# GpSimd's one-time constants split over three fronts, and folded products in another PSUM bank

## The chip, the cores and the metric

The kernel runs on one core of one Trainium2 chip. The metric is the device time of one execution in microseconds. Before the change three timed runs gave 3811.62, 3811.1 and 3802.32 us, a median of 3811.1. One more execution was profiled.

The core has five engines with a queue each, in program order: PE (TensorE, matmuls; its weight loads are listed as PEld), DVE (VectorE), ACT (ScalarE), POOL (GpSimd) and SP (SyncE, which here only issues DMAs). They are tied together by semaphores alone.

## The reference

The input x has 16 batches of 512 tokens with 128 features. It goes through six blocks, each with a residual:

```
x = x + 0.5 * moe8(layernorm(x))               # 8 experts, top 2, relu      "ffn"
x = x + causal_attention(layernorm(x))         # one head of 128             "attn0"
x = x + 0.5 * moe8(layernorm(x))               #                             "ffn"
x = x + 0.5 * L1(layernorm(x))                 #                             "pre", "heads", "moe"
x = x + linear_attention(layernorm(x))         # (Q K^T V) P, no softmax     "linear"
x = x + 0.5 * L1(layernorm(x))                 #                             "pre", "heads", "moe"
L1(y): y = y + gqa16(rmsnorm(y, g1)); y + moe4(rmsnorm(y, g2))
```

gqa16 is causal attention with rotary embedding, 16 query heads of 8 features over 4 key heads. moe4 has 4 experts, top 2, a hidden size of 384 and silu(h1) * h3. In the linear block the products Wk Wq^T and Wv P don't depend on x.

## The kernel before

A batch stays in SBUF through all six blocks. Two streams (s = 0 and 1) work on two batches at a time, and each engine's program is the two streams' stages interleaved tick by tick by `weave` (L427), which goes by fixed weights per tick; so the order of each engine's queue is fixed when the program is built. `walk` (L441) builds it: first a lead-in in which stream 1 alone runs ffn, attn0, ffn and pre on its first batch; then `fold()` on PE and ACT; then eight turns, of which the middle six are a hardware loop.

Each block opens with a *front*: DVE takes statistics of the four 128x128 tiles and writes `sums` (L1156 to L1171), POOL raises them to the power -0.5 into `roots` (L1058) and signals `rstd_ready`, DVE normalises the four tiles (L1180), PE transposes them (L577), and ACT copies the result from PSUM to `xT` (L883).

In an ffn block DVE then ranks the experts for the router (`largest`, L1195 to L1208, called twice: twelve small steps from L1203 on, each waiting for the one before) and writes the weights `wroute` (L1226). Only then does it add the experts' outputs to X (L1241, four steps per expert, one operand in PSUM and one in SBUF), and PE's third expert output waits for the first of these to free its bank (L627).

POOL also makes constants once, in `set_up` (L1039), behind its part of the very first front. In order: the fills of Vp; the three mark tiles (`marks`, L1013) and the copies that spread them over the upper 64 partitions of Qs, Kd and Ks of both streams (L1037); a wait for the DMA loads; causalb; and the gains multiplied into mproj, gate and w13 (w1 and w3 of the four experts). Its last instruction raises `const_ready`. PE waits for that in the first attn0 (L650), and SP ahead of everything that it issues after the loads (L494). The helper `own` (L1004) puts a wait for the instruction just issued behind it, so that the next one on POOL begins when it is done.

What the constants are for: causalb in attn0; mproj in pre; the marks in Qs, Kd and Ks and the ones in Vp in heads; gate and w13 in moe.

`fold` on PE (L583) multiplies WkT with WqT and WvT with Wp into banks 0 and 1 and waits for `fold_ready`, which ACT raises when it has copied both to SBUF (AT and C, L873 to L877). AT and C are used in linear alone. Bank 0 is also where the warming matmuls (`keep_warm`, L589) of stream 0's first front write.

Of the kernel before, what the change touches and what calls it, by code (L numbers as in the profile page):

```python
# [7 lines left out]
ALU = mybir.AluOpType  # L8
ACT = mybir.ActivationFunctionType
# [3 lines left out]
P = 128  # L13
# [57 lines left out]
def macaron_kernel(nc, ins, out):  # L71
    x_dram = ins["x"]
    B, S, D = x_dram.shape
    T = S // P
# [4 lines left out]
    H, KV = 16, 4  # L79
# [23 lines left out]
    S0, S1, Y0, Y1 = (0, 4), (1, 5), (2, 6), (3, 7)  # L103
# [80 lines left out]
    with ExitStack() as ctx:  # L184
# [11 lines left out]
        def once(name):  # L196
            return Rises(ctx.enter_context(nc.semaphore(name)), 1)

        bank = ctx.enter_context(nc.psum_tensor("bank", [P, 8, 512], F32))
# [4 lines left out]
        causal = sb("causal", [P, P])  # L204
# [20 lines left out]
        C = sb("C", [P, P])  # L225
# [94 lines left out]
        ffn_loaded = once("ffn_loaded")  # L320
        warm_ready = once("warm_ready")
        const_ready = once("const_ready")
        fold_pe = once("fold_pe")
        fold_ready = once("fold_ready")
        x_loaded = rises("x_loaded", 16)
# [96 lines left out]
        def idle(ticks):  # L422

            for _ in range(ticks):
                yield
# [59 lines left out]
        @block.sync  # L485
        def _(sp):
            sp.dma_start(Xin[1][:, :, :], x_v[1]).then_inc(x_loaded[1].sem, 16)
            sp.dma_start(ident[:, :], ins["ident"]).then_inc(ident_loaded.sem, 16)
            for dst, src in ffn_loads:
                sp.dma_start(dst, src).then_inc(ffn_loaded.sem, 16)  # L490
            for dst, src in loads:
                sp.dma_start(dst, src).then_inc(loaded.sem, 16)
            sp.dma_start(Xin[0][:, :, :], x_v[0]).then_inc(x_loaded[0].sem, 16)
            sp.wait_ge(const_ready.sem, 1)  # L494

            def ffn(n, f, s, batch):
                yield from idle(FFN)

            def attn0(n, f, s):
                yield from idle(ATTN0)  # L500

            def linear(n, f, s):
                yield from idle(LINEAR)

            def moe(n, f, s, batch, load):
                if load is not None:

                    sp.wait_ge(y_used[s].sem, y_used[s].at(n, T))
                    sp.dma_start(Xin[s][:, :, :], x_v[load.times(2, s)]).then_inc(x_loaded[s].sem, 16)
                yield from idle(MOE - 1)  # L510
                if batch is not None:

                    sp.wait_ge(down_used[s].sem, down_used[s].at(n, NE1 * T))
                    sp.dma_start(out_v[batch.times(2, s)], X[s][:, :, :]).then_inc(x_free[s].sem, 16)
                yield

            def pre(n, f, s):
                yield from idle(FRONT)

                sp.wait_ge(proj_ready[s].sem, proj_ready[s].at(n, 1))  # L520
                sp.dma_start(Qs[s][MAXROW:MAXROW + PART, :, :], Qs[s][CLEAR:CLEAR + PART, :, :])\
                    .then_inc(stacked[s].sem, 16)
                yield
                yield
                readies = (part0_ready, part1_ready, part2_ready)

                def queries(a):

                    sp.wait_ge(readies[a][s].sem, readies[a][s].at(n, 1))
                    sp.dma_start(Qs[s][a * HD:(a + 1) * HD, :, :], q_part[s][:, a, :]).then_inc(q_stacked[s].sem, 16)  # L530

                def keys(a):

                    sp.wait_ge(readies[a][s].sem, readies[a][s].at(n, 2))
                    for c in range(PART):
                        r = (a * PART + c) * HD
                        sp.dma_start(Ks[s][r:r + HD, :, :], k_part[s][:, a, :]).then_inc(k_stacked[s].sem, 16)

                def blocks(heads, signal):

                    for c in range(1, PART):
                        sp.dma_start(Qs[s][c * QROWS:(c + 1) * QROWS, heads, :], Qs[s][0:QROWS, heads, :])\
                            .then_inc(signal[s].sem, 16)

                queries(0)
                keys(0)
                yield
                yield
                queries(1)
                queries(2)  # L550
                keys(1)
                yield
                keys(2)
                sp.wait_ge(q_stacked[s].sem, q_stacked[s].at(n, PART * 16))
                blocks(slice(0, REP), stacked)
                sp.wait_ge(k_stacked[s].sem, k_stacked[s].at(n, PART * PART * 16))
                sp.dma_start(Kd[s][0:ROWS, 0:1, :], Ks[s][0:ROWS, 0:1, :]).then_inc(stacked[s].sem, 16)
                sp.dma_start(Kd[s][0:ROWS, 1:, :], Ks[s][0:ROWS, 1:, :]).then_inc(rest_stacked[s].sem, 16)
                blocks(slice(REP, H), rest_stacked)
                yield  # L560

            def heads(n, s):
                yield from idle(HEADS)

            walk(ffn, attn0, linear, moe, pre, heads, sp)
            for stream in range(2):
                sp.wait_ge(x_free[stream].sem, 16 * TURNS)
# [3 lines left out]
        def _(pe):  # L571
# [10 lines left out]

            def fold():  # L583

                mm(bank[:, 0, 0:P], WkT[:, :], WqT[:, :], start=True, stop=True)
                mm(bank[:, 1, 0:P], WvT[:, :], Wp[:, :], start=True, stop=True).then_inc(fold_pe.sem, 1)
                pe.wait_ge(fold_ready.sem, 2)

            def keep_warm(b, count):  # L589

# [13 lines left out]
            def ffn(n, f, s, batch):  # L604
                yield from front(f, s, XN[s], S0[s], WARM["ffn"])
                if f.is_zeroth():
                    pe.wait_ge(ffn_loaded.sem, 16 * len(ffn_loads))
                x = xT[s][:, :]
                for e in range(NE0 + 1):
                    if e == 0:  # L610
# [259 lines left out]
        def _(act):  # L870
            A = nc.scalar.activation

            def fold():  # L873

                act.wait_ge(fold_pe.sem, 1)
                A(AT[:, :], bank[:, 0, 0:P], ACT.Copy).then_inc(fold_ready.sem, 1)
                A(C[:, :], bank[:, 1, 0:P], ACT.Copy).then_inc(fold_ready.sem, 1)  # L877

            def front(f, s):
                yield  # L880
# [119 lines left out]
        def _(pool):  # L1000
# [3 lines left out]
            def own(i):  # L1004

                pool_own.rise(pool, i)
                pool.nop(nofuse=True)
# [5 lines left out]
            def marks():  # L1013
# [10 lines left out]
                for i in (2, 1, 0):  # L1024
# [6 lines left out]
                                    base=CLEAR - 1, pattern=[[0, P]], channel_multiplier=-1))  # L1031
                own(G.affine_select(out=ones_rows[:, :], in_=ones_rows[:, :], compare_op=ALU.is_ge, fill=1.0,
                                    base=-MARK, pattern=[[0, P]], channel_multiplier=1))
                for dst, mark, n in ((Qs, q_mark, H * T), (Kd, k_mark, KV * T), (Ks, ones_rows, KV * T)):
                    for stream in range(2):
                        v = dst[stream][64:P, :, :].rearrange("p h (t q) -> p (h t) q", t=T)
                        own(G.tensor_copy(v, mark[64:P, :].unsqueeze(1).to_broadcast([P - 64, n, P])))  # L1037

            def set_up():  # L1039

                for stream in range(2):
                    own(G.memset(Vp[stream][:, :, :, :], 0.0))
                    for b in range(2):
                        own(G.memset(Vp[stream][:, :, b::2, DEN + b:DEN + b + 1], 1.0))
                marks()
                pool.wait_ge(loaded.sem, 16 * len(loads))
                pool.nop(nofuse=True)
                G.tensor_copy(causalb[:, :], causal[:, :])
                G.tensor_scalar(mproj[:, :], mproj[:, :], gain[:, 0:1], None, ALU.mult)
                G.tensor_scalar(gate[:, :], gate[:, :], gain[:, 1:2], None, ALU.mult)  # L1050
                G.tensor_scalar(w13[:, :, :, :], w13[:, :, :, :], gain[:, 1:2], None, ALU.mult)\
                    .then_inc(const_ready.sem, 1)

            def front(f, s, layer, root):

                wait(sums_ready[s], f, 1)
                kinds = slice(0 if layer else 1, 2 if root else 1)
                G.tensor_tensor(roots[s][:, kinds, :], sums[s][:, kinds, :], minus_half[:, kinds, :], ALU.pow)\  # L1058
                    .then_inc(rstd_ready[s].sem, 1)
                yield  # L1060
                yield
                yield

            def ffn(n, f, s, batch):
                yield from front(f, s, True, False)
                if s == 1 and f.is_zeroth():
                    set_up()
                yield from idle(FFN - FRONT)

            def attn0(n, f, s):  # L1070
                yield from front(f, s, True, False)
                yield from idle(ATTN0 - FRONT)

            def linear(n, f, s):
# [63 lines left out]
        def _(dve):  # L1138
            V_ = nc.vector

            def own(i):

                dve_own.rise(dve, i)
# [212 lines left out]
            def pre(n, f, s):  # L1356
# [21 lines left out]
                for c, (rope, part, rest) in enumerate(qk):  # L1378
# [3 lines left out]
                    if c == 0:  # L1382
                        yield
                dve.wait_ge(proj_ready[s].sem, proj_ready[s].at(n, 3))
                v = bank[:, Y1[s], 0:T * HK].rearrange("p (t v d) -> p t v d", t=T, v=KV)
                for b in range(2):
                    i = V_.tensor_copy(Vp[s][:, :, b::2, b * HD:(b + 1) * HD], v[:, :, b::2, :])
# [94 lines left out]
```

## Time and profile before

| | us |
|---|---|
| timed runs | 3811.62, 3811.1, 3802.32 (median 3811.1) |
| profiled execution, its own time | 3806.99 |
| its span, first to last instruction | 3805.1 |
| busy: PE, DVE, ACT, POOL | 3319.7, 2606.3, 1670.3, 1268.6 |
| lead-in: first instruction of heads on PE | 119.98 |

The profile gives for each engine what it did when, for how long, and what ended the idle time before an instruction. Busy shares are means over the whole span. The change concerns the first 120 us of 3805, where stream 1 runs alone, so the views of that stretch tell more than the totals.

### The profile page before, as it was taken

What the parts mean: (1) busy time and instruction counts of PE and PEld (TensorE: products, weight loads), DVE (VectorE), ACT (ScalarE), POOL (GpSimd) and SP (SyncE); (2) the same over time, 40 slices, a digit from 0 to 9 for tenths busy, and PEclk for the clock granted to TensorE, in tenths of its full rate; (3) what the DMA queues carried; (4) which work ended last, traced back from release to release, by engine and by line L of the source; (5) the groups of instructions that cost most, each with busy time, mean ns of one, the idle gap of its engine ahead of it and who ended that gap; (6) DMA issues with size and microseconds to landing.
All of it is one profiled execution on the core that took longest, in us unless ns stands there. A gap on an engine that the chain in (4) does not pass through costs nothing.

```text
span 3805.1 us, 72572 instructions
## 1 busy us (share of the span) xinstructions
PE 3319.7 (87%) x21293; PEld 1989.2 (52%) x21508; DVE 2606.3 (68%) x7331; ACT 1670.3 (44%) x3059; POOL 1268.6 (33%) x2337
## 2 busy tenths in 40 slices
PE   6788898889898998989989899897988979889897
PEld 4454555455554555545555455554555545555454
DVE  4676766757677576775767757777667675677764
ACT  2436344354443543445435444354443444434534
POOL 4224332343223432234322343233422334233333
PEclk8899999999999999999999999999999999999998
DMA  2110100101101011020110201101001010010110
GB/s 58 23 24 21 23 7 21 42 2 24 27 2 43 2 24 26 2 43 2 24 26 3 43 1 24 26 7 38 6 19 27 19 26 12 13 23 20 21 23 4
DMA packets 62097, 78.06 MB, mean 21 GB/s; under 512 B 8264, under 2 KB 55888, under 8 KB 60048
## 3 DMA queue, kind: packets, MB, share of 16 engines
q1 hardware_dynamic: 59760, 71.55, 8.8%
q8 instruction: 186, 3.05, 0.3%
q14 instruction: 231, 1.89, 0.2%
q10 hardware_dynamic: 1920, 1.57, 0.1%
HBM read 9.13 MB, written 4.19 MB: 4 GB/s over the span
## 4 chain that ended last, share of the span: by engine, by line
PE 61%; DVE 21%; issue 8%; POOL 4%; ACT 4%; DMA 1%; ACTq 1%; DVEq 1%; POOLq 0%; SPq 0%
PE bank L739 8%; PE bank L835 7%; PE bank L733 7%; DVE nmax L1401 6%; PE bank L751 6%; PE bank L821 5%; PE bank L619 5%; PE bank L629 5%; PE bank L783 3%; PE bank L577 3%; DVE stats L1156 2%; PE bank L784 2%; DVE work L1342 1%; POOL roots L1058 1%; ACT work L988 1%
## 5 line engine op out<-in xcount | busy, mean ns | idle before, releaser
L1401 DVE TENSOR_REDUCE nmax<-bank 128x1 f32<-128x512 f32 (+3 forms) x1408 | 841.5, 636 | 242.3 <-PE bank L784 228.7
L988 ACT ACTIVATE work<-bank 128x512 f32<-128x512 f32 x1280 | 727.1, 601 | 491.1 <-PE bank L821 363.1
L1124 POOL TENSOR_SCALAR_AFFINE_SELECT work<-work 128x256 f32<-128x256 f32 (+1 forms) x1280 | 468.9, 370 | 1032.5 <-ACT work L988 1018.9
L1089 POOL TENSOR_TENSOR work<-work 128x512 f32<-128x512 f32 x384 | 513.3, 1340 | 673.3 <-DVE work L1342 528.1
L821 PE MATMUL bank<-Qs,Ks 128*128 128x256 bf16 (+3 forms) x1928 | 429.6, 300 | 97.9 <-DVE nmax L1401 85.5
L1342 DVE SCALAR_TENSOR_TENSOR work<-work,bank 128x512 f32<-128x512 f32 x384 | 262.7, 684 | 320.9 <-PE bank L739 302.0
L751 PEld LDWEIGHTS bank<-w,work 128*128 128x128 f32 x3072 | 391.3, 191 | 152.4 <-issue 126.8
L783 PE MATMUL bank<-Ks,Qs 128*128 128x128 bf16 (+2 forms) x1536 | 389.5, 287 | 89.4 <-DVE nmax L1401 62.6
L733 PE MATMUL bank<-xT,w 128*128 128x512 f32 x768 | 414.6, 622 | 17.8 <-ACT work L947 14.8
L944 ACT ACTIVATE work<-bank 128x512 f32<-128x512 f32 x384 | 228.4, 595 | 448.2 <-PE bank L733 447.7
L739 PE MATMUL bank<-xT,w 128*128 128x512 f32 x768 | 405.3, 610 | 22.2 <-DVE work L1342 22.1
L751 PE MATMUL bank<-w,work 128*128 128x128 f32 x3072 | 404.6, 276 | 12.8 <-POOL work L1089 11.5
L835 PE MATMUL bank<-work,Vp 128*32 128x512 f32 (+3 forms) x4096 | 362.5, 449 | 31.2 <-POOL work L1124 31.2
L784 PE MATMUL bank<-Kd,Qs 128*128 128x128 bf16 x2048 | 360.6, 226 | 5.9 <-DVE nmax L1401 5.1
L1058 POOL TENSOR_TENSOR roots<-sums,minus_half 128x4 f32<-128x4 f32 (+1 forms) x128 | 149.4, 1167 | 546.1 <-DVE sums L1169 230.8
L892 ACT ACTIVATE work<-bank,b 128x512 f32<-128x512 f32 x256 | 176.0, 688 | 313.7 <-PE bank L619 311.1
L783 PEld LDWEIGHTS bank<-Ks,Qs 128*128 128x128 bf16 x1536 | 154.2, 102 | 289.1 <-DVE nmax L1401 115.8
L629 PEld LDWEIGHTS bank<-W,work 128*128 128x128 f32 x2048 | 261.9, 193 | 79.4 <-issue 58.0
L821 PEld LDWEIGHTS bank<-Qs,Ks 128*128 128x128 bf16 x2048 | 165.3, 98 | 260.3 <-DVE nmax L1401 134.4
L1241 DVE SCALAR_TENSOR_TENSOR X<-bank,wroute,X 128x128 f32<-128x128 f32 x960 | 266.8, 342 | 29.5 <-PE bank L629 20.1
L619 PE MATMUL bank<-xT,W 128*128 128x512 f32 x512 | 282.7, 636 | 0.4
L629 PE MATMUL bank<-W,work 128*128 128x128 f32 x2048 | 277.5, 279 | 5.3 <-DVE X L1241 3.7
(161 smaller groups left out, 4134.6 us busy)
## 6 DMA issues: line engine op xcount, KB each, us to landing
Qs<-Qs SPq DMA_DIRECT2D x64, 288.0 KB
Qs<-q_part SPq DMA_DIRECT2D x96, 128.0 KB
Ks<-k_part SPq DMA_DIRECT2D x288, 32.0 KB
Kd<-Ks SPq DMA_DIRECT2D x32, 216.0 KB
Qs<-Qs SPq DMA_DIRECT2D x64, 96.0 KB
Xin<-in_x SPq DMA_DIRECT2D x16, 256.0 KB, 5.5
out_x<-X SPq DMA_DIRECT2D x16, 256.0 KB, 2.3
w<-in_w SPq DMA_DIRECT2D x3, 768.0 KB, 6.2
```

The costliest lines, as they stand in the source:

```text
L619: mm(bank[:, S0[s] + e % 2, :], W1[:, e, :], x, start=True, stop=True).then_inc(z_ready[s].sem, 1)
L629: i = mm(bank[:, (Y1, Y0)[d % 2][s], t * P:(t + 1) * P], hT[s][:, d % 2, t * P:(t + 1) * P], W2[:, d, :], start=True, stop=True)
L733: mm(bank[:, S0[s], :], w13[:, 0, e, c * P:(c + 1) * P], x, start=True, stop=True)\
L739: mm(bank[:, S1[s], :], w13[:, 1, e, c * P:(c + 1) * P], x, start=True, stop=True)\
L751: i = mm(bank[:, (Y1, Y0)[e % 2][s], t * P:(t + 1) * P], gT[s][:, u % GR, t * P:(t + 1) * P], w2[:, e, c, :], start=(c == 0 and t == 0), s ...
L783: mm(bank[:, b, c * w:c * w + t * P], q, Ks[s][:, g, 0:t * P], start=True, stop=True)
L821: i = mm(bank[:, b, col:col + (T - q0) * P], Ks[s][:, g, kt * P:(kt + 1) * P], Qs[s][:, g * REP + j, q0 * P:], start=True, stop=True)
L835: i = mm(bank[32 * j:32 * j + 32, AV[s], q0 * P:], Vp[s][:, kt, g, :], E[s][:, (g * TU + u) % RING, col:col + (T - q0) * P], start=(kt == ...
L988: A(E[s][:, m % RING, :], bank[:, ring_bank(("t", (g, u)), s), :], ACT.Exp, scale=float(HD) ** -0.5).then_inc(e_ready[s].sem, 1)
L1089: G.tensor_tensor(gT[s][:, u % GR, :], upT[s][:, u % 2, :], h1T[s][:, u % 2, :], ALU.mult)\
L1124: G.affine_select(out=v, in_=v, compare_op=ALU.is_ge, fill=0.0, base=0, pattern=pat, channel_multiplier=-1).then_inc(e_masked[s].sem, 1)
L1401: V_.tensor_reduce(nmax[s][:, g % 2, heads[0]:heads[0] + c, t], src, AX_X, ALU.max, negate=True).then_inc(mx_used[s].sem, 1)
```

## The change

POOL's `set_up` is split in three. `set_up_first` stays behind the first front (ffn) and holds the marks, their copies into Qs, causalb and mproj; it raises `const_ready`. `set_up_keys` stands behind the second front (attn0) and holds the copies into Kd and Ks and the fills of Vp. `set_up_weights` stands behind the third front (the second ffn) and holds gate and w13; it raises a new semaphore, `marks_ready`. The last two begin with a wait for that front's own `rstd_ready`. SP's wait ahead of its later issues is now for `marks_ready`, and DVE waits for it once, ahead of its first copy into Vp in pre.

The folded products go to two halves of one bank, Y1[0] (bank 3), instead of banks 0 and 1, and PE's wait for `fold_ready` moves from behind the products into stream 0's first ffn, behind its front.

```diff
-            sp.wait_ge(const_ready.sem, 1)
+            sp.wait_ge(marks_ready.sem, 1)
...
-                mm(bank[:, 0, 0:P], WkT[:, :], WqT[:, :], start=True, stop=True)
-                mm(bank[:, 1, 0:P], WvT[:, :], Wp[:, :], start=True, stop=True).then_inc(fold_pe.sem, 1)
-                pe.wait_ge(fold_ready.sem, 2)
+                mm(bank[:, Y1[0], 0:P], WkT[:, :], WqT[:, :], start=True, stop=True)
+                mm(bank[:, Y1[0], P:2 * P], WvT[:, :], Wp[:, :], start=True, stop=True).then_inc(fold_pe.sem, 1)
...
+                if s == 0 and f.is_zeroth():
+                    pe.wait_ge(fold_ready.sem, 2)
...
-                A(AT[:, :], bank[:, 0, 0:P], ACT.Copy).then_inc(fold_ready.sem, 1)
-                A(C[:, :], bank[:, 1, 0:P], ACT.Copy).then_inc(fold_ready.sem, 1)
+                A(AT[:, :], bank[:, Y1[0], 0:P], ACT.Copy).then_inc(fold_ready.sem, 1)
+                A(C[:, :], bank[:, Y1[0], P:2 * P], ACT.Copy).then_inc(fold_ready.sem, 1)
...
-                for dst, mark, n in ((Qs, q_mark, H * T), (Kd, k_mark, KV * T), (Ks, ones_rows, KV * T)):
-                    for stream in range(2):
-                        v = dst[stream][64:P, :, :].rearrange("p h (t q) -> p (h t) q", t=T)
-                        own(G.tensor_copy(v, mark[64:P, :].unsqueeze(1).to_broadcast([P - 64, n, P])))
-
-            def set_up():
-
+                spread(Qs, q_mark, H * T)
+
+            def spread(dst, mark, n):
+
+                for stream in range(2):
+                    v = dst[stream][64:P, :, :].rearrange("p h (t q) -> p (h t) q", t=T)
+                    own(G.tensor_copy(v, mark[64:P, :].unsqueeze(1).to_broadcast([P - 64, n, P])))
+
+            def set_up_first():
+
+                marks()
+                pool.wait_ge(loaded.sem, 16 * len(loads))
+                pool.nop(nofuse=True)
+                G.tensor_copy(causalb[:, :], causal[:, :])
+                G.tensor_scalar(mproj[:, :], mproj[:, :], gain[:, 0:1], None, ALU.mult)\
+                    .then_inc(const_ready.sem, 1)
+
+            def set_up_keys(f):
+
+                wait(rstd_ready[1], f, 1)
+                spread(Kd, k_mark, KV * T)
+                spread(Ks, ones_rows, KV * T)
                 for stream in range(2):
                     own(G.memset(Vp[stream][:, :, :, :], 0.0))
                     for b in range(2):
                         own(G.memset(Vp[stream][:, :, b::2, DEN + b:DEN + b + 1], 1.0))
-                marks()
-                pool.wait_ge(loaded.sem, 16 * len(loads))
-                pool.nop(nofuse=True)
-                G.tensor_copy(causalb[:, :], causal[:, :])
-                G.tensor_scalar(mproj[:, :], mproj[:, :], gain[:, 0:1], None, ALU.mult)
-                G.tensor_scalar(gate[:, :], gate[:, :], gain[:, 1:2], None, ALU.mult)
+
+            def set_up_weights(f):
+
+                wait(rstd_ready[1], f, 1)
+                own(G.tensor_scalar(gate[:, :], gate[:, :], gain[:, 1:2], None, ALU.mult))
                 G.tensor_scalar(w13[:, :, :, :], w13[:, :, :, :], gain[:, 1:2], None, ALU.mult)\
-                    .then_inc(const_ready.sem, 1)
+                    .then_inc(marks_ready.sem, 1)
...
                 if s == 1 and f.is_zeroth():
-                    set_up()
+                    set_up_first()
+                if s == 1 and isinstance(f.turn, int) and f.turn * f.step + f.first == 2:
+                    set_up_weights(f)
...
             def attn0(n, f, s):
                 yield from front(f, s, True, False)
+                if s == 1 and n.is_zeroth():
+                    set_up_keys(f)
...
                 dve.wait_ge(proj_ready[s].sem, proj_ready[s].at(n, 3))
+                if s == 1 and n.is_zeroth():
+                    dve.wait_ge(marks_ready.sem, 1)
```

## Rows read from the trace of the kernel before

**Rows 1.** Chain of waits, 12 to 52 us: start us, us, what.

```profile
38.72 7.86 issue
46.58 1.05 POOL roots L1058
47.65 1.13 DVE XN L1180 x4
```

**Rows 2.** Timeline of POOL: start us, us, instruction, shapes, how many [idle before].

```profile
6.74 0.53 POOL L1042 MEMSET Vp<- 128x512 f32 x1
8.99 0.20 POOL L1021 MEMSET q_mark<- 128x128 f32 x1
14.73 7.01 POOL L1037 CAST Qs<-q_mark 64x8192 bf16<-64x8192 f32 x1
29.02 3.92 POOL L1037 CAST Kd<-k_mark 64x2048 bf16<-64x2048 f32 x2
37.18 0.29 POOL L1048 CAST causalb<-causal 128x128 bf16<-128x128 f32 x1 [0.19 <-POOL Ks L1037]
37.45 0.85 POOL L1049 TENSOR_SCALAR mproj<-mproj,gain 128x224 f32<-128x224 f32 x1
38.30 0.29 POOL L1050 TENSOR_SCALAR gate<-gate,gain 128x4 f32<-128x4 f32 x1
38.57 8.03 POOL L1051 TENSOR_SCALAR w<-w,gain 128x3072 f32<-128x3072 f32 x1
66.47 1.01 POOL L1058 TENSOR_TENSOR roots<-sums,minus_half 128x4 f32<-128x4 f32 x1 [18.85 <-DVE sums L1164]
```

**Rows 3.** Timeline of DVE, 0 to 136 us, same columns.

```profile
12.38 0.19 DVE L1203 TENSOR_TENSOR tie<-score,top 128x32 f32<-128x32 f32 x1
...
14.67 0.19 DVE L1208 TENSOR_TENSOR hot<-hot 128x32 f32<-128x32 f32 x1
14.89 6.89 DVE L1226 SCALAR_TENSOR_TENSOR wroute<-hot,score 128x32 f32<-128x32 f32 x1
21.82 1.13 DVE L1241 SCALAR_TENSOR_TENSOR X<-bank,wroute,Xin 128x128 f32<-128x128 f32 x4
...
38.50 0.17 DVE L1164 TENSOR_SCALAR sums<-mv 128x4 f32<-128x4 f32 x1
...
72.84 0.19 DVE L1203 TENSOR_TENSOR tie<-score,top 128x32 f32<-128x32 f32 x1
...
77.79 1.12 DVE L1241 SCALAR_TENSOR_TENSOR X<-bank,wroute,X 128x128 f32<-128x128 f32 x4 [2.29 <-PE bank L629]
```

**Rows 4.** Timeline of all engines, two short stretches, DVE and POOL.

```profile
224.10 1.26 POOL L1089 TENSOR_TENSOR work<-work 128x512 f32<-128x512 f32 x1
224.15 1.30 DVE L1180 TENSOR_SCALAR XR<-X,mv,roots 128x128 f32<-128x128 f32 x1
...
487.52 0.41 POOL L1124 TENSOR_SCALAR_AFFINE_SELECT work<-work 128x256 f32<-128x256 f32 x1 [0.65 <-ACT work L988]
...
487.56 0.45 DVE L1180 TENSOR_SCALAR XN<-X,mv,roots 128x128 f32<-128x128 f32 x1
```

**Rows 5.** Two lines by source: durations ns, min/median/max, first and last start.

```profile
L1180 DVE TENSOR_SCALAR XN<-X,mv,roots x320: 329/339/558, 47.7 to 3673.0; 128x128 f32<-128x128 f32 x160
...
L1037 POOL CAST Kd<-k_mark x2: 1894/1894/1894, 29.0 to 31.0; 64x2048 bf16<-64x2048 f32 x2
```

**Rows 6.** Windows: length, busy us of each engine, PE's granted clock, DMA share, GB/s.

```profile
27.20:30.60 3.40, 3.40 (x22) 2.44 (x21) 2.26 (x8) 1.27 (x3) 3.27 (x2) 1.00 0.00 0
...
67.38:77.62 10.24, 8.25 (x25) 5.74 (x26) 3.78 (x18) 1.97 (x3) 0.09 (x1) 0.50 0.00 0
```

**Rows 7.** Timeline of PE around the fold; then SP's longest wait.

```profile
108.80 2.32 PE L592 MATMUL bank<-zeros,identb 128*128 128x512 bf16 x5 [2.70 <-ACT C L877]
119.98 0.48 PE L783 MATMUL bank<-Ks,Qs 128*128 128x384 bf16 x1 [8.87 <-issue]
...
SPq L520 <- PE bank L761: 80.6, 1, 80.6
```

More of the change, by code:

```diff
@@ L322, in macaron_kernel @@
         const_ready = once("const_ready")
+        marks_ready = once("marks_ready")
         fold_pe = once("fold_pe")
```

## The prediction

> **What bounds the kernel now.** I read the page first for the whole: TensorE is busy 87% of a 3805.1 us span, but the diff touches only what runs once, ahead of the loop. So the next view was the chain of waits over the first 52 us. There GpSimd (POOL) owns the path without a break from its first mark to 47.6 us. The last stretch of that is the scaling of w13, 7.86 us marked "issue" because nothing is waited for, then the roots of the second front, then DVE's four normalisations [rows 1]. DVE had its sums for that front at 38.50 + 0.17 = 38.67 [rows 3], and POOL took them up at 46.58, when w13 was done: 38.57 + 8.03 = 46.60 [rows 2]. So 7.9 us are lost, and all later work of the lead-in (one stream alone, every engine in program order) shifts with them. That is the most the change could win.
>
> The second thing to see is in DVE's timeline. The step that ends the ranking of the experts, wroute (L1226), takes 6.89 us, where its neighbours of the same size take 0.19 [rows 3]. It began at 14.89, just behind POOL's first copy of marks into Qs (14.73, 7.01 long), and ended at 21.78, when that copy ended at 21.74 [rows 2]. While the second copy ran, from 21.87 on, the X steps behind it took their usual 1.13 for four [rows 3]. Two more places show the same: a normalisation of 1.30 us that ends 0.09 behind a 1.26 us POOL product, and one of 0.45 that ends 0.08 behind a POOL select that had come into the middle of its series [rows 4]; a normalisation has a median of 0.34 [rows 5]. So two kinds of DVE step, those with two operands in SBUF and the normalisation (L1180), stand still while POOL reads SBUF; the X steps, with one operand in PSUM, do not. A DVE step that began 0.06 ahead of POOL (14.67 against 14.73) went through at its 0.19.
>
> The Trainium skill says of this, in "SBUF — State Buffer", section "Who interferes with whom", that the port pair of the two engines is an exclusive lock: whoever starts first holds it for the whole instruction, and tensor_scalar on DVE can take the pair too. The rows agree; by that rule the pieces moved behind the fronts land on just those instructions that can be held.
>
> **The change part by part.** The profiled execution took 3806.99 us for its span of 3805.1; the sum is made against that. The median shown, 3811.1, is 4.1 above it, and the four executions (3811.62, 3811.1, 3802.32, 3806.99) have a mean of 3808.0.
>
> *First part (marks, Qs, mproj, behind front 1).* The Vp fills leave: q_mark starts at 6.74 instead of 8.99, 2.25 earlier [rows 2], so the first Qs copy runs from 12.48 to 19.49 and the second, 0.13 later, from 19.62 to 26.63. (The gap of 0.13 is 3.92 - 2 x 1.894 of the Kd pair [rows 2, 5].) The ranking is a chain of twelve DVE steps 0.23 apart from L1203 at 12.38 to wroute at 14.89 [rows 3]. Before, eleven of them were done when the copies began. Now the first is on its way (0.10 ahead) and the second, L1204 at 12.61, is held to 19.5. Then the reduce L1205, which reads one operand, takes 0.23, so L1206 comes at 19.8, after the second copy has begun at 19.62, and is held to 26.7. Next are causalb at 26.63 + 0.20 = 26.83 and mproj at 27.1 to 27.95 (37.18, 37.45 and 0.85 before [rows 2]); L1200 slips in, L1203 at 27.16 is held to 28.0, and five steps are left: wroute ends at 28.0 + 5 x 0.23 = 29.1 instead of 21.78. The waiting for the loads costs 0 to 0.6: the DMA engines are silent from 27.2 [rows 6]; I take 0. Everything of the first FFN hangs on wroute, so the sums come 7.3 later, at 46.0, the roots start 0.15 behind, and the normalisation 1.05 behind that: 47.2 instead of 47.65. Nearly the whole gain is spent: **-0.45 us**. If the ranking were held by one copy only (to 19.5, as it was to 21.7), the gain would be the 7.8 in full; that is the bound below.
>
> *Second part (Kd, Ks, Vp, behind front 2).* With R the end of the roots, DVE's four normalisations start at R + 0.03, 0.26 apart (1.13 for four [rows 1]). POOL waits for the same signal and starts the first Kd copy at R + 0.13. The first normalisation is ahead; the second, due at R + 0.29, is held to R + 2.02; the third goes in the gap; the second Kd copy starts at R + 2.15 and holds the fourth, due at R + 2.28, to R + 4.04. The series ends at R + 4.12 instead of R + 1.15: **+3.0 us**. From below 0 (POOL arrives after the series), from above +5 (one more copy of 1.894 and its gap gets in). I take 3.0. The Ks copies and fills end about R + 10.6, under the attention, whose larger DVE steps read PSUM; POOL is next needed for the third front, some 19 us behind R (66.47 - 47.62 before).
>
> *Third part (gate, w13, behind front 3).* R is the end of the roots (66.47 + 1.01 before [rows 2]). gate starts at R + 0.13 and lasts 0.29, w13 starts 0.13 later at R + 0.55 and lasts 8.03 [rows 2]. The normalisations are due at R + 0.03, 0.29, 0.55 and 0.81: the fourth surely meets w13, the third may; either way the series ends about R + 8.7 to 8.9 instead of R + 1.15: **+7.5 us**, with nothing else to do meanwhile. No row has a POOL TENSOR_SCALAR beside a DVE step that can be held. The nearest rows are the copy and the product, which hold DVE throughout [rows 2 to 4], so the price lies between 0 and 7.8, and I take 7.5. When w13 ends, the ranking, 5.4 behind the roots (72.84 - 67.48), is free of it.
>
> The same section of the Trainium skill counts every GpSimd instruction that reads SBUF, whatever its operation; by it the price is the 7.5.
>
> *Fold and waits.* The two products still take their time; the wait behind them goes, so the five warming matmuls that waited 2.70 us for the copy of C [rows 7] run earlier. Behind them TensorE waits for the stacked rows anyway until 119.98, 8.87 idle; the 2.7 become idle there: 0. The granted clock is at 0.50, the 1.2 GHz level, around such pauses (the stretch 67.38 to 77.62 [rows 6]); that bounds what a longer or differently placed pause does in the three fronts together at about -2 to +3; I take 0. The new wait for fold_ready stands some 15 us behind the copies, and behind it only that FFN. SP's wait for marks_ready ends at about 79, and its next issue waits until 101 anyway (80.6 us of idle on L520 [rows 7]); DVE's stands at the copy into Vp near 109: both 0, and both still covered when w13 lands 10 later.
>
> Sum: -0.45 + 3.0 + 7.5 = **+10 us**, 3817 on the profiled execution, and 3808.0 + 10 = **3818** on the mean of the four; that is 7 above the median, 0.18%.
>
> **Rivals.** (a) *w13 misses the normalisations*: POOL takes at least 0.26 us longer to its start than I count. Then w13 runs from about R + 1.2 to R + 9.2 and catches the ranking at R + 5.4: eleven steps of 0.23 remain, and X starts at R + 11.8 instead of 77.79 - 67.48 = R + 10.3 [rows 2, 3]: +1.5 for +7.5, and the sum is +4: 3812. Against it: the select of rows 4 came into a running series and held the next step at once. (b) *Faster*: the long wroute is not the port, or the ranking gets between the copies. The place that decides is the second normalisation: at 39.9 (38.67 + 0.15 + 1.05) the gain is 7.8, and if the two later parts hold nothing either, 3800. For it: the chain of waits shows POOL and not DVE as the path before 47 us. Against it: 1.30 and 0.45 us in places far apart with the same ends [rows 4]. (c) *Worse*: the second part holds the series once more (+2) and TensorE's clock comes back later after the longer pauses (+2 to +3): +14 or 15, 3822 to 3824. For it: the low stretch of 10.24 us behind front 3 [rows 6] was longer than the pause. Against it: two of the three pauses replace others. (d) *Nothing changes*: the port holds the first part as counted, and both later parts fall beside the normalisations, giving -0.45 + 1.5: 3809.
>
> **How the numbers follow.** Forecast 0.64, (a) 0.12, (b) 0.07, (c) 0.12, (d) 0.05. Executions of the same kernel lie 3802 to 3812, so a measurement can tell about 0.3%, 11.4 us, from no change. The forecast's own range is 3811 to 3824 (its +7 to +13 and the scatter of a median). With (a), (c) and most of (d) the range is 3806 to 3827, leaving out (b) and the tails of the others. Slower by over 0.3%, above 3822.5, takes some 0.2 of the forecast's chance and most of (c): 0.23. Faster, under 3799.7, is half of (b) and a little scatter: 0.05. Within 0.3%: 0.72.
>
> **What would show it.** In the changed kernel: L1204 and L1206 of the first FFN near 7 us each, the second front's normalisation starting near 47; then a series of L1180 of about 4 us with Kd copies in it; then one L1180 of about 8 us under w13 (L1051's successor), with the third ranking undisturbed; and the stacked wait of the heads about 10 later than 119.98. I am wrong if the second normalisation starts before 45, if the third series is 1.1 long, or if a ranking step is held in the second FFN.

## The result and the profile after

The changed kernel takes 3818.53 us (median of 22 runs, 3808.91 to 3827.02) against 3810.72 for the kernel before (22 runs, 3794.92 to 3817.23). The ratio is 1.0025, with a 95% interval of 1.0018 to 1.0033: some 9.5 us slower (7 to 13; the medians differ by 7.81), just inside what was called no change. The profiled execution has a span of 3818.4 us against 3805.1.

Runs of one kernel scatter by some 20 us, so the place to look is the lead-in, which ends with the first matmul of heads on TensorE. It scatters too, but by 1 to 2 us: up to the second normalisation the changed kernel and e1, e2, e6, e7 and e8 below have the same code, and it comes at 45.87 to 47.37 in their profiles. The start of heads was 119.98 [rows 7]. This is the same row after (timeline of PE: start us, us, instruction, what ended the idle time):

```profile
129.79 0.48 PE L785 MATMUL bank<-Ks,Qs 128*128 128x384 bf16 x1 [11.75 <-DMA Kd<-Ks]
```

The lead-in is 9.81 us longer. What lies behind it took 3688.6 us in this execution (3818.4 - 129.79) against 3685.1 before; in the experiments below, which leave that code alone but for the wait on the fold, it takes 3680.8 to 3695.7. So the other 3.5 us of the span lie within the scatter.

Where the 9.81 us are, in DVE's timeline after (columns as in [rows 3]; the normalisation is now L1200, wroute L1246):

```profile
12.89 6.67 DVE L1226 TENSOR_TENSOR hot<-tie,top 128x32 f32<-128x32 f32 x1
...
20.04 6.67 DVE L1223 TENSOR_TENSOR tie<-score,top 128x32 f32<-128x32 f32 x1
...
27.69 0.19 DVE L1246 SCALAR_TENSOR_TENSOR wroute<-hot,score 128x32 f32<-128x32 f32 x1
27.92 1.13 DVE L1261 SCALAR_TENSOR_TENSOR X<-bank,wroute,Xin 128x128 f32<-128x128 f32 x4
...
44.66 0.17 DVE L1184 TENSOR_SCALAR sums<-mv 128x4 f32<-128x4 f32 x1
46.06 4.27 DVE L1200 TENSOR_SCALAR XN<-X,mv,roots 128x128 f32<-128x128 f32 x4 [1.23 <-POOL roots L1074]
...
69.69 8.84 DVE L1200 TENSOR_SCALAR XN<-X,mv,roots 128x128 f32<-128x128 f32 x4 [1.19 <-POOL roots L1074]
```

Three of these normalisations by themselves, from narrower windows of the same timeline (the second and fourth of the second front, the fourth of the third):

```profile
46.32 1.92 DVE L1200 TENSOR_SCALAR XN<-X,mv,roots 128x128 f32<-128x128 f32 x1
48.42 1.91 DVE L1200 TENSOR_SCALAR XN<-X,mv,roots 128x128 f32<-128x128 f32 x1
70.46 8.07 DVE L1200 TENSOR_SCALAR XN<-X,mv,roots 128x128 f32<-128x128 f32 x1
```

And POOL's timeline beside it:

```profile
12.48 14.18 POOL L1042 CAST Qs<-q_mark 64x8192 bf16<-64x8192 f32 x2
...
27.13 0.89 POOL L1050 TENSOR_SCALAR mproj<-mproj,gain 128x224 f32<-128x224 f32 x1
...
46.16 4.08 POOL L1042 CAST Kd<-k_mark 64x2048 bf16<-64x2048 f32 x2
...
69.82 0.38 POOL L1066 TENSOR_SCALAR gate<-gate,gain 128x4 f32<-128x4 f32 x1 [0.17 <-POOL roots L1074]
70.37 8.07 POOL L1067 TENSOR_SCALAR w<-w,gain 128x3072 f32<-128x3072 f32 x1 [0.17 <-POOL gate L1066]
```

Two steps of the first ranking last 6.67 us, and end at 19.56 and 26.71, with POOL's two Qs copies (19.5 and 26.66). Before, one step was held so, and the ranking was over by 21.78 [rows 3]; now wroute ends at 27.88. The series of four normalisations, 1.13 before [rows 1], takes 4.27 beside the Kd copies and 8.84 beside w13, and ends 0.09 behind w13 (78.53 against 78.44). The chain of waits after shows who has the path now; before, this stretch was POOL's:

```profile
12.89 6.68 DVE hot L1226
...
20.04 6.67 DVE tie L1223
```

### The profile page after: what moved, and what is told of

It reads as the page before. It is cut to its first block, busy times and chain, and to the rows that moved or that the text cites. A ratio compares the mean times of both kernels' runs of the same rounds, so it can differ in the third digit from the quotient of the medians.

```text
span 3818.4 us, 72576 instructions
## 1 busy us (share of the span) xinstructions
PE 3321.0 (87%) x21293; PEld 1988.6 (52%) x21508; DVE 2621.9 (69%) x7331; ACT 1669.5 (44%) x3059; POOL 1264.7 (33%) x2337
## 4 chain that ended last, share of the span: by engine, by line
PE 60%; DVE 22%; issue 8%; ACT 4%; POOL 3%; DMA 1%; ACTq 1%; DVEq 1%; POOLq 0%; SPq 0%
PE bank L741 7%; PE bank L837 7%; PE bank L735 7%; DVE nmax L1423 7%; PE bank L753 6%; PE bank L823 5%; PE bank L621 5%; PE bank L631 4%; PE bank L785 3%; PE bank L578 3%; DVE stats L1176 2%; PE bank L786 2%; DVE work L1362 1%; ACT work L990 1%; POOL roots L1074 1%
```

## The experiments

Two theories stood against each other. *Port*: DVE's two-operand steps and its normalisations stand still while POOL works in SBUF, and the change has put POOL's long pieces on them. *Pause*: the time went to TensorE's low clock behind longer pauses and to more waits on POOL, and the long DVE steps are where it shows. The ratios are to runs of the kernel before on the same chip. In the diffs the argument lists that pass the batch (n, nth) on are left out.

| kernel | heads start, us | median, us | before, us | ratio (95%) |
|---|---|---|---|---|
| before | 119.98 | | | |
| changed | 129.79 | 3818.53 | 3810.72 | 1.0025 (1.0018 to 1.0033) |
| e1 both later parts behind the series | 119.06 | 3809.97 | 3804.41 | 1.0004 (0.9993 to 1.0015) |
| e2 e1, weights behind the ranking | 118.94 | 3807.46 | 3804.41 | 1.0002 (0.9990 to 1.0015) |
| e3 only the Qs copies behind the ranking | 115.89 | 3803.47 | 3804.41 | 0.9996 (0.9987 to 1.0005) |
| e4 e2 and e3 together | 105.27 | 3794.99 | 3804.41 | 0.9970 (0.9958 to 0.9983) |
| e5 kernel before, copies behind the ranking | 120.35 | 3808.49 | 3806.90 | 1.0002 (0.9990 to 1.0014) |
| e6 changed, old fold | 130.55 | 3824.37 | 3806.90 | 1.0039 (1.0025 to 1.0054) |
| e7 fill in w13's place | 122.73 | 3807.17 | 3806.90 | 0.9998 (0.9985 to 1.0011) |
| e8 fills beside the ranking | 119.89 | 3810.24 (one run) | 3808.73 | |
| e9 kernel before, new fold | 120.17 | 3807.12 | 3808.73 | 0.9997 (0.9985 to 1.0010) |
| e10 e4, old fold | 106.73 | 3796.02 | 3808.73 | 0.9969 (0.9958 to 0.9981) |

### e1: the later parts wait for the end of the series

```diff
             def set_up_keys(f):
-                wait(rstd_ready[1], f, 1)
+                wait(normed[1], f, 1)
...
             def set_up_weights(f):
-                wait(rstd_ready[1], f, 1)
+                wait(normed[1], f, 1)
```

> The changed kernel, but the second and third part wait for the end of the front's normalisations (normed) instead of the roots. Port theory (DVE steps are held while POOL reads SBUF): the second series of L1200 takes 1.1 us instead of 4.3 (-3.2), the third 1.1 instead of 8.8 (-7.7); w13 then runs on into the third ranking, which it holds by its first two-operand step, +1.5. Heads start on PE at 129.8 - 9.4 = 120.4, the time is 3818.5 - 9.4 = 3809. Pause theory (the time went to TensorE's low clock behind longer pauses and to the added waits on POOL, and the long DVE steps are only where it shows): the waits stay as many, so within 2 us of 3818.5.

Heads start at 119.06, 10.7 earlier than in the changed kernel, with as many waits on POOL; the pause theory had 0 to 2. DVE's timeline, third front:

```profile
66.26 1.11 DVE L1200 TENSOR_SCALAR XN<-X,mv,roots 128x128 f32<-128x128 f32 x4 [1.19 <-POOL roots L1074]
...
71.59 2.77 DVE L1223 TENSOR_TENSOR tie<-score,top 128x32 f32<-128x32 f32 x1
...
76.87 1.12 DVE L1261 SCALAR_TENSOR_TENSOR X<-bank,wroute,X 128x128 f32<-128x128 f32 x4
```

The series is back at 1.11. As the port theory had it, a ranking step is now held, for 2.77 us: it came at 71.59 and was let go at 74.36. But it should have ended with w13, and it didn't: w13 ran on to 76.05 (68.02 + 8.03), and the step behind it took its 0.19. POOL's timeline and DVE's:

```profile
68.02 8.03 POOL L1067 TENSOR_SCALAR w<-w,gain 128x3072 f32<-128x3072 f32 x1 [0.17 <-POOL gate L1066]
```

```profile
74.40 0.19 DVE L1224 TENSOR_TENSOR tie<-tie,rank 128x32 f32<-128x32 f32 x1
```

And the price was not the 1.5 expected. Against e2 the lead-in is longer by 0.12, which is inside its scatter.

### e2: the weights wait for the ranking

```diff
             def set_up_weights(n):
-                wait(normed[1], f, 1)
+                wait(route_ready[1], n, 1)
```

This diff is against e1.

> As the one before, but the third part waits for the third front's ranking (route_ready). Port theory: w13 now lies beside steps that read PSUM, nothing is held, so both series take 1.1 and the ranking keeps its 0.2 per step: -10.9, heads at 118.9, 3807.6. Against the one before it -1.5. If X steps with one operand in PSUM were held after all, one of them would take up to 8 us and the time would be 3812 to 3816. Pause theory: 3817 to 3820.

Heads start at 118.94, the 118.9 expected. In DVE's timeline the first X steps come 0.44 earlier than in e1 and now wait for TensorE; the next group comes 0.12 earlier:

```profile
73.94 0.19 DVE L1246 SCALAR_TENSOR_TENSOR wroute<-hot,score 128x32 f32<-128x32 f32 x1
76.43 1.13 DVE L1261 SCALAR_TENSOR_TENSOR X<-bank,wroute,X 128x128 f32<-128x128 f32 x4 [2.30 <-PE bank L631]
```

That is why the held ranking cost so little in e1: there are 2.3 us between the weights and TensorE's first expert output, and a hold that ends 1.69 ahead of w13 makes the step only 2.58 longer. The expectation had counted these 2.3 us, but had the hold last to w13's end. And w13, from 74.78 to 82.81 here, runs beside sixteen X steps, in groups of four at 1.12 to 1.13 as ever: steps with one operand in PSUM are not held.

### e3: the Qs copies wait for the first ranking

```diff
+                wait(route_ready[1], n, 1)
                 spread(Qs, q_mark, H * T)
```

> The changed kernel, but only the two Qs copies wait for the first ranking (route_ready); the second and third part stay as in the change. Port theory: wroute ends near 15 instead of 27.9, the first X step follows PE's first output near 16.9 (-11.0), and with the pause of PE gone up to 1.7 more; the copies end near 29.3 and mproj near 30.5, before the sums at 32 to 34. The two later holds stay as they are. Heads at 117 to 119, 3806 to 3808. Pause theory: a shorter pause saves the 1.7 at most, 3817.

13.9 us off the lead-in, more than the 11 to 12.7 expected; the pause theory had 1.7. In DVE's timeline the weights are there at 13.80, and X follows TensorE's output at 15.18, where 16.9 was expected:

```profile
13.61 0.19 DVE L1247 SCALAR_TENSOR_TENSOR wroute<-hot,score 128x32 f32<-128x32 f32 x1
15.18 1.12 DVE L1262 SCALAR_TENSOR_TENSOR X<-bank,wroute,Xin 128x128 f32<-128x128 f32 x4 [1.38 <-PE bank L631]
```

The ranking itself began 1.1 us earlier in this execution (the step at 12.22 in the changed kernel came at 11.14), so about that much of the 13.9 is not the edit's: TensorE's transposes and router products ahead of it took 0.66 and 1.06 us here, 1.11 and 1.85 in the changed kernel. The two later holds stayed: 4.41 and 8.84 for the series.

### e4: all three

```diff
+                wait(route_ready[1], n, 1)
                 spread(Qs, q_mark, H * T)
...
             def set_up_keys(f):
-                wait(rstd_ready[1], f, 1)
+                wait(normed[1], f, 1)
...
             def set_up_weights(n):
-                wait(rstd_ready[1], f, 1)
+                wait(route_ready[1], n, 1)
```

> All three: Qs copies behind the first ranking, keys behind the second series, weights behind the third ranking. Port theory: -10.9 and -11.0 to -12.7 add up, for they are in series: heads at 106 to 108, 3795 to 3797, faster than the kernel before by 14 to 16. Pause theory: 3815 to 3818. If the parts overlapped, so that one hold covered another, the sum would fall short by what is covered.

Heads start at 105.27: 24.5 earlier than in the changed kernel, where e2 and e3 alone give 10.85 and 13.9, 24.75 together. The holds lie in series and add up. About 1 us of it is chance, as in e3 (the step at 11.14 there comes at 11.24 here); e10, where it comes at 12.24, starts heads 23.8 earlier than e6, the changed kernel with the same fold. The ratio to the kernel before is 0.9970 (0.9958 to 0.9983), some 11 us (6 to 16) where 14 to 16 had been expected, and e10 confirms it: faster than both kernels, by the small amount that a lead-in can give. DVE's timeline, fronts two and three:

```profile
32.73 1.11 DVE L1201 TENSOR_SCALAR XN<-X,mv,roots 128x128 f32<-128x128 f32 x4 [1.23 <-POOL roots L1075]
...
53.70 1.11 DVE L1201 TENSOR_SCALAR XN<-X,mv,roots 128x128 f32<-128x128 f32 x4 [1.19 <-POOL roots L1075]
```

### e5: the kernel before, with its copies behind the ranking

```diff
+                wait(route_ready[1], nth, 1)
                 for dst, mark, n in ((Qs, q_mark, H * T), (Kd, k_mark, KV * T), (Ks, ones_rows, KV * T)):
```

> The kernel before, with its copies into Qs, Kd and Ks waiting for the first ranking. Wroute is no longer held for 6.9 us, so the sums of the second front are there near 33 instead of 38.7; but POOL's chain is only moved by 0.3. Port theory: POOL still ends near 47, the hold was covered, the second normalisation starts near 48.0 and the time is that of before within 1 us (3811). If the held wroute was on the path in the kernel before, -5: 3806.

DVE's timeline, the second front:

```profile
32.42 0.83 DVE L1165 TENSOR_SCALAR sums<-mv 128x4 f32<-128x4 f32 x1
48.31 1.11 DVE L1181 TENSOR_SCALAR XN<-X,mv,roots 128x128 f32<-128x128 f32 x4 [15.05 <-POOL roots L1059]
```

And POOL's timeline, the last piece of set_up:

```profile
39.22 8.03 POOL L1052 TENSOR_SCALAR w<-w,gain 128x3072 f32<-128x3072 f32 x1
```

The sums are there at 33.25, 5.4 earlier than before, and wait 14 us for POOL. Heads start 0.37 later, the ratio is 1.0002. So the 6.89 us of wroute in the kernel before cost nothing: POOL's chain covered it. In the changed kernel, where POOL no longer is the path, a hold of that kind is all price.

Whether that hold comes at all hangs on some 0.2 us. In the kernel before wroute came 0.16 behind the first copy; in e9 below, whose lead-in has the same code up to the fold, it came 0.06 ahead of the copy (14.80) and went through, and heads still started at 120.17. DVE's timeline in e9:

```profile
14.74 0.19 DVE L1227 SCALAR_TENSOR_TENSOR wroute<-hot,score 128x32 f32<-128x32 f32 x1
```

Moving the copies alone is worth nothing (e5), splitting alone less than nothing (the change), and splitting with the two later parts out of the way about 1 us, no more than the scatter (e2); with the Qs copies out of the way too, heads start 13 to 15 us earlier (e10, e4).

### e6, e9 and e10: the fold

e6 is the changed kernel, e10 is e4, each with the old fold; e9 is the kernel before with the new one. The diff is that of e9, and those of e6 and e10 have its fold turned round; the wait's new place and ACT's two copies go along, as in the change:

```diff
-                mm(bank[:, 0, 0:P], WkT[:, :], WqT[:, :], start=True, stop=True)
-                mm(bank[:, 1, 0:P], WvT[:, :], Wp[:, :], start=True, stop=True).then_inc(fold_pe.sem, 1)
-                pe.wait_ge(fold_ready.sem, 2)
+                mm(bank[:, Y1[0], 0:P], WkT[:, :], WqT[:, :], start=True, stop=True)
+                mm(bank[:, Y1[0], P:2 * P], WvT[:, :], Wp[:, :], start=True, stop=True).then_inc(fold_pe.sem, 1)
...
```

> The changed kernel with its fold undone: products in banks 0 and 1 and PE's wait right behind them. If the fold's part of the change is worth 0, as forecast: 3818.5 within 1 us, heads at 129.8. If the earlier warming matmuls cost (the longer pause ahead of heads and a lower clock behind it): 1 to 3 us faster than the changed kernel. If the later wait helps: slower by up to 2.7.

> The kernel before with the fold's part of the change alone. If it is worth 0 (the stacked rows set the start of heads): heads at 119.98 within 0.3, the time of before within 0.1%. If the 2.7 us of PE's wait were on the path: 3 us faster. If the warming matmuls, now earlier, leave a lower clock for heads: 1 to 5 us slower.

> The kernel with all three parts moved (e4), but the fold as before. If the fold is worth 0: heads near 105.3, the same gain against before as e4 had, 0.3% (some 11 to 15 us). If the fold's part carried some of it, as the slower time of the split without the fold could mean: 0.1 to 0.2% less.

e6 left this open: its heads start 0.76 later than the changed kernel's and its ratio is higher, though the intervals overlap. e9 and e10 settle it. The time from the fourth front's first normalisation to heads is 23.68 us before, 23.68 in the changed kernel, 23.74 in e6, 23.67 in e9 and 23.76 in e10: under 0.1 us for the fold. e9 has a ratio of 0.9997, and e10 gains what e4 gains. PE's timeline in e9 shows the 2.7 us moved, not saved:

```profile
106.09 2.13 PE L591 MATMUL bank<-zeros,identb 128*128 128x512 bf16 x5
120.17 0.48 PE L784 MATMUL bank<-Ks,Qs 128*128 128x384 bf16 x1 [11.95 <-DMA Kd<-Ks]
```

The warming matmuls run 2.7 earlier than at 108.80, and the idle time ahead of heads grows from 8.87 [rows 7] to 11.95. Why e6's ratio is 0.0014 above the changed kernel's isn't settled; its tail behind heads took 3692.0 in the profile, inside the scatter.

### e7 and e8: does POOL have to read?

The prediction tied both kinds of hold to POOL's reading of SBUF. A fill writes and reads nothing. e7 puts one behind the third roots (first diff), e8 three beside the ranking (second):

```diff
                 own(G.tensor_scalar(gate[:, :], gate[:, :], gain[:, 1:2], None, ALU.mult))
+                own(G.memset(work[0][:, 0:6, :], 0.0))
+                wait(route_ready[1], n, 1)
```

```diff
-                wait(rstd_ready[1], f, 1)
+                wait(normed[1], f, 1)
+                for _ in range(3):
+                    own(G.memset(work[0][:, 0:6, :], 0.0))
+                wait(route_ready[1], n, 1)
                 own(G.tensor_scalar(gate[:, :], gate[:, :], gain[:, 1:2], None, ALU.mult))
```

Both also have the keys wait for the end of the second series, as in e1. Both diffs are against the changed kernel; w13, and in e8 gate too, is scaled behind the ranking.

> Keys behind the second series as in the second kernel; behind the third roots POOL fills 3072 floats per partition of an unused buffer with zeros, which writes and doesn't read SBUF, and scales w13 behind the ranking. The fill should take about 3.2 us (six times the 0.52 of the Vp fill). If only POOL's reads hold the normalisations: the third series takes 1.1, heads at 118.9, 3807.6. If its writes hold them too: the fourth step of the series is held to the end of the fill, the series takes about 3.9, heads at 121.6, 3810.3.

> Keys behind the second series; behind the third series POOL fills the unused buffer three times (2.66 us each, about 8.2 in all), which writes and reads nothing, and gate and w13 are scaled behind the ranking. The ranking starts about 3.8 us behind the series, in the middle of the fills. If any POOL instruction holds the two-operand steps as it holds the normalisations: one step of the ranking takes 1 to 2.5 us. If only a POOL instruction that reads SBUF holds them: all thirteen take 0.2, as without POOL.

The timeline of e7, all engines, 69.2 to 71.6 us:

```profile
68.86 2.92 DVE L1202 TENSOR_SCALAR XN<-X,mv,roots 128x128 f32<-128x128 f32 x2
68.97 2.66 POOL L1067 MEMSET work<- 128x3072 f32 x1
```

The third and fourth normalisation end at 71.71 and 71.78, 0.08 and 0.15 behind the fill: held, though POOL reads nothing. The series takes 3.44 for 1.11. The start of heads, 122.73 where 121.6 was expected, has 1.4 us of scatter in it: the second front's normalisation came at 47.37, against 45.95 in e1 with the same code up to there. POOL's timeline in e8, third front:

```profile
68.25 8.21 POOL L1067 MEMSET work<- 128x3072 f32 x3 [1.27 <-DVE XN L1203]
```

And DVE's timeline in e8, the first two and the last of the ranking's two-operand steps:

```profile
72.34 0.19 DVE L1226 TENSOR_TENSOR tie<-score,top 128x32 f32<-128x32 f32 x1
72.56 0.19 DVE L1227 TENSOR_TENSOR tie<-tie,rank 128x32 f32<-128x32 f32 x1
...
74.81 0.20 DVE L1249 SCALAR_TENSOR_TENSOR wroute<-hot,score 128x32 f32<-128x32 f32 x1
```

All ranking steps take 0.19 or 0.20 in the midst of the fills. So the fill, which only writes, leaves two-operand steps alone and holds normalisations. The Trainium skill draws such a line in "SBUF — State Buffer", section "Who interferes with whom": an instruction with two SBUF inputs contends with a GpSimd instruction that reads SBUF and not with one that only writes it, while a 2-port mode, which `tensor_scalar` can enter, contends with GpSimd. These runs agree, with 0.19 beside 2.92 us under the same kind of fill; that the normalisations run in such a mode is not shown by them.

## Why the prediction was right, and where a step missed

The forecast was 3818 and +10 us; the median is 3818.53, and the lead-in is 9.81 us longer in the traces. That both agree so closely is in part luck: the runs of the kernel before have a median of 3810.72, not the 3808.0 that the forecast started from, so by medians the change is 7.81, and the steps below miss by -1.1, +0.2, +0.6 and +0.2 us, which nearly cancel. By steps:

- *First part, -0.45 forecast, -1.59 measured* (second normalisation at 46.06 for 47.65). One step is held per copy, as forecast. But the ranking began 0.16 earlier, and two steps began ahead of the first copy, not one (L1224 at 12.44, the copy at 12.48); so other steps were held (L1226, then L1223). And the last three, beside mproj, took 0.19 to 0.24 where one had been reckoned as held to mproj's end: wroute ended at 27.88, not 29.1. So this term is mis-sized by 1.2 in the ranking, and in all six kernels with this code: wroute ends at 27.83 to 27.88. What follows it scatters: the second normalisation comes at 45.87 to 47.37, the later the lower the granted clock from 28 to 34 us (0.64 in e2, 0.61 in the changed kernel, 0.50 in e7).
- *Second part, +3.0 forecast, +3.16 measured* (a series of 4.27 for 1.11). The second and the fourth normalisation are held, 1.92 and 1.91. From the end of the series to the next sums it takes 18.17 us, 0.6 more than before (17.56), where the forecast had 0. That is inside the scatter too: e9, with the code of the kernel before up to there, takes 18.68.
- *Third part, +7.5 forecast, +7.73 measured.* The fourth normalisation meets w13, as reckoned. That a POOL TENSOR_SCALAR holds a normalisation like a copy does had no row then; it has one now: 8.07 us beside 8.07.
- *Fold and waits, 0 forecast, under 0.1 measured* (e9, e10).
- The rest up to heads gives back 0.1. Sum: -1.59 + 3.16 + 0.6 + 7.73 - 0.1 = 9.8.

Two statements failed. "While POOL reads SBUF" fits the ranking and is too narrow for the normalisations (e7); no term hung on it, as every piece that mattered reads. And rival (a) charged 1.5 for a held third ranking, because it held the step to w13's end. In e1 the step was let go 1.69 before that, and the first X step came 10.61 behind the series' start, against 10.28 in e2: 0.33, and heads start 0.12 later. With that, rival (a) would have come out near +2.6 and not +4.

One thing was neither expected nor settled: why in e1 the held ranking step ended at 74.36, with w13 running to 76.05, and the two-operand steps behind it took their 0.19 while w13 still ran. The normalisation beside w13 was held to the very end. The rule that the prediction cites from the Trainium skill ("SBUF — State Buffer", section "Who interferes with whom"), a hold for the whole instruction, fits that normalisation and not the step of e1; the measured 1.69 us decide. If POOL has read all its input some time before its last write, that follows, as e7 and e8 part reads from writes; that it has was not tried. The free steps beside mproj fit less well: the first came 0.06 behind mproj's start and took 0.19.

## What to carry to other kernels

Work moved off a waiting engine lands beside other work, and what it lands on decides: put GpSimd's long SBUF pieces beside VectorE steps that take one operand from PSUM, and behind the series of normalisations or small two-operand steps, not on them. The trigger is the handle: waiting for the roots put POOL right into the series, while one signal later (the end of the series for the keys, of the ranking for the weights) the same pieces hold nothing (e2, e4). And a stall that costs nothing today, like the held wroute, has to be priced again in the change that takes its cover away.

## What the hardware showed that was not expected

- A running series of DVE steps doesn't keep the other engine out. A Kd copy that began 0.10 us behind the first of four back-to-back normalisations held the second, which came 0.16 after it; it ended 0.09 behind the copy. Nor is a start ahead of POOL always enough: in e7 the third normalisation started 0.11 ahead of the fill (68.86 against 68.97), while the second still ran (to 68.94), and was held for 2.85 us.
- A fill holds normalisations (two of them, 2.92 us together, under a fill of 2.66) and not the two-operand steps (0.19).
- Very small steps can be held too: in e5 the sums, four numbers per partition, took 0.83 for 0.17 beside the copies (0.38 in e9).
- The same stretch behind the lead-in took 3680.8 to 3695.7 us in profiles of kernels that don't differ there, 15 us for a change of 10. The start of heads in the trace told kernels apart that the total time did not, though it scatters by 1 to 2 us itself.
